# Running tables of a rank stage: one copy per step of eight chunks in place of one per chunk

### What is the reference?

```python
def _L3_gnn_ref(x, edge_index, edge_attr, u, batch, W1a, b1a, W1b, b1b, W2a, b2a, W2b, b2b):
    row, col = (edge_index[0], edge_index[1])
    h = jnp.concatenate([x[row], edge_attr], axis=1)
    h = jax.nn.relu(h @ W1a + b1a) @ W1b + b1b
    sums = jax.ops.segment_sum(h, col, num_segments=n_nodes)
    counts = jax.ops.segment_sum(jnp.ones((h.shape[0],), dtype=h.dtype), col, num_segments=n_nodes)
    agg = sums / jnp.clip(counts, 1.0)[:, None]
...
edge_index = jnp.stack([src, dst])
h = jnp.maximum(_layernorm(x, axis=-1), 0.0)
x = x + _L0_gnn_ref(h, edge_index, ...)
...
x = x + _L3_gnn_ref(h, edge_index, edge_attr_64, ...)
```

### What was edited?

The running table is no longer updated in place. At the start of a step PE writes the table into nine column regions of one PSUM bank with one matmul on a constant matrix (`carried`, which holds the identity for the low part and minus one unit for the carry) and a broadcast of the last region's copy. Then chunk c's counts are added by one matmul to regions c+1 to 8, and ACT copies all nine regions by one instruction. The eight look-ups of a step follow in a row, each with its own region. The carry is read by DVE straight from region 4 in the middle of `prepare`, and is added to all eight high tables by one instruction. The attribute products stand in a row and use three PSUM banks in turn, one for each half of a step, the counts per destination are a matmul of their own for each chunk, the per-chunk `keep_awake` is gone, and GpSimd waits for the rows of its own step by a count of two a step.

```diff
-        t_all = held[:, 256:256 + 4 * 32].bitcast(fp16)
-        t_sb = [[t_all[0:SPAN, 64 * (2 * k + c):64 * (2 * k + c) + TILES] for c in range(2)] for k in range(2)]
-        units, tile_of = (held[0:SPAN, 1000 + k:1001 + k] for k in range(2))
+        t_all = held[:, 1600:1600 + 2 * 224].bitcast(fp16)
+        t_sb = [t_all[:, 448 * k:448 * k + (BODY + 1) * TILES].rearrange("p (c n) -> p c n", n=TILES) for k in range(2)]
+        carried = held[:, 2060:2060 + P // 2].bitcast(fp16)
+        units, tile_of = (held[:, 1000 + k:1001 + k] for k in range(2))
         twice = held[0:TILES, 1008:1008 + SPAN]
-        carry_b = held[0:TILES, 1128:1192].bitcast(bf16)[:, 0:SPAN]
-        low, seen, over = (held[0:TILES, 1192 + 64 * k:1192 + 64 * k + TILES] for k in range(3))
+        low, over = (held[0:TILES, 1192 + 64 * k:1192 + 64 * k + TILES] for k in range(2))
         low_i, high_i = (held[0:TILES, 1384 + 64 * k:1384 + 64 * k + TILES].bitcast(i32) for k in range(2))
-        over_b = held[0:TILES, 1512:1544].bitcast(bf16)[:, 0:TILES]
...
-            ("vector", lambda e, _: e.tensor_scalar(carry_b, twice, float(-UNIT), None, op0=ALU.mult), 1),
+            ("vector", lambda e, _: e.memset(carried, 0.0), 1),
+            ("vector", lambda e, _: e.tensor_scalar(carried[0:TILES, 0:SPAN], twice, float(-UNIT), None, op0=ALU.mult), 1),
+            ("vector", lambda e, _: e.tensor_copy(carried[HALF:SPAN, 0:TILES], ident[HALF:SPAN, HALF:SPAN]), 1),
+            ("vector", lambda e, _: e.tensor_copy(carried[HALF:SPAN, HALF:SPAN], ident[HALF:SPAN, HALF:SPAN]), 1),
             ("vector", lambda e, _: e.memset(t_all, 0.0), 1),
-            ("vector", lambda e, _: e.tensor_copy(t_sb[0][0][0:TILES, :], high_i), 1),
-            ("vector", lambda e, _: e.tensor_copy(t_sb[0][1][0:TILES, :], high_i), 1),
+            ("vector", lambda e, _: e.tensor_copy(t_sb[0][0:TILES, 0:BODY, :], high_i.unsqueeze(1).broadcast_to([TILES, BODY, TILES])), 1),
             ("vector", lambda e, _: e.memset(units, 1.0), 1),
             ("vector", lambda e, _: e.memset(units[0:HALF, :], float(UNIT)), 1),
-            ("vector", lambda e, _: e.tensor_scalar(tile_of, iota_p[0:SPAN, :], float(HALF), None, op0=ALU.subtract), 1),
+            ("vector", lambda e, _: e.tensor_scalar(tile_of, iota_p[:, :], float(HALF), None, op0=ALU.subtract), 1),
             ("vector", lambda e, _: e.tensor_copy(tile_of[0:HALF, :], iota_p[0:HALF, :]), 1),
             ("tensor", lambda e, _: e.matmul(psum[:, 0, 0:256], lhsT=blank[:, 0:P], rhs=blank[:, 0:256], start=True, stop=True), 1),
-            ("tensor", lambda e, _: e.matmul(psum[0:SPAN, 0, 0:TILES], lhsT=twice, rhs=low, start=False, stop=True,
-                                             skip_group_check=True), 1),
-            ("scalar", lambda e, _: e.copy(t_sb[0][0][HALF:SPAN, :], psum[HALF:SPAN, 0, 0:TILES]), 1),
+            ("tensor", lambda e, _: e.matmul(psum[0:SPAN, 6, 0:TILES], lhsT=twice, rhs=low, start=True, stop=True), 1),
+            ("scalar", lambda e, _: e.copy(t_sb[1][HALF:SPAN, BODY, :], psum[HALF:SPAN, 6, 0:TILES]), 1),
...
-            turned = [room(BODY * P // 2).bitcast(fp16)[0:SPAN, :] for _ in range(2)]
+            turned = [room(BODY * P // 2).bitcast(fp16) for _ in range(2)]
...
-            def terms(k, c):
-                return psum[:, 3 + 2 * k + c // 4, (c % 4) * D:(c % 4 + PAIR) * D]
-
+            def half_bank(n, half):
+                return 3 + (2 * n + half) % 3
+
+            running = psum[:, 6, 0:(BODY + 1) * TILES].rearrange("p (c n) -> p c n", n=TILES)
             by_low = slice(2 * HALF + TILES + P, 2 * HALF + TILES + 2 * P)
-            by_dst, by_src, by_both = slice(0, SPAN), slice(2 * HALF, 2 * HALF + TILES), slice(2 * HALF, 2 * HALF + TILES + P)
+            by_dst, by_src, by_lane = slice(0, 2 * HALF), slice(2 * HALF, 2 * HALF + TILES), slice(2 * HALF + TILES, 2 * HALF + TILES + P)
...
-                        e.wait_ge(s_step, n + 1)
+                        if n >= 2:
+                            e.wait_ge(s_terms, n - 1)
                         e.dma_start(attr[n % 2], t["attr_pairs"][:, n * (SLOTS * P):(n + 1) * (SLOTS * P)]).then_inc(s_attr[n % 2], 16)
                         if n + 1 < STEPS:
                             load_drow(n + 1)
@@ -675,51 +676,54 @@
                         keep_awake(e, psum[:, 1 + n % 2, BODY * TILES:512], n < 2)
 
                     def one(i, k, n):
+                        e.wait_ge(s_early, n + 1)
+                        if n:
+                            e.wait_ge(s_table, n)
+                            e.wait_ge(s_carry, n)
+                        e.matmul(running, lhsT=carried, rhs=t_sb[1 - k][:, BODY:BODY + 1, :].broadcast_to([P, BODY + 1, TILES]),
+                                 start=True, stop=True)
+                        for c in range(BODY):
+                            last = e.matmul(running[:, c + 1:BODY + 1, :], lhsT=hot[k][:, c, by_dst],
+                                            rhs=hot[k][:, c, by_src].unsqueeze(1).broadcast_to([P, BODY - c, TILES]),
+                                            start=False, stop=True, skip_group_check=True)
+                        last.then_inc(s_update, 1)
+
+                        e.wait_ge(s_attr[k], 16 * i + 16)
+                        for c in range(0, BODY, PAIR):
+                            half, at = c // 4, c // PAIR * P
+                            if c % 4 == 0 and 2 * n + half >= 3:
+                                e.wait_ge(s_row, 2 * n + half - 2)
+                            last = e.matmul(psum[:, half_bank(n, half), c % 4 * D:(c % 4 + PAIR) * D], lhsT=attr[k][:, at:at + P],
+                                            rhs=W["edge"][:, :, :].rearrange("p c n -> p (c n)"), start=True, stop=True)
+                        last.then_inc(s_terms, 1)
+
                         e.wait_ge(s_hot, n + 1)
                         e.wait_ge(s_pick, n + 1)
-                        e.wait_ge(s_row, n + 1)
-                        e.wait_ge(s_attr[k], 16 * i + 16)
                         for c in range(BODY):
-                            if c % PAIR == 0:
-                                at = c // PAIR * P
-                                e.matmul(terms(k, c), lhsT=attr[k][:, at:at + P], rhs=W["edge"][:, :, :].rearrange("p c n -> p (c n)"),
-                                         start=True, stop=True)
-                            e.matmul(look(k)[:, c, :], lhsT=same[k][:, c, :], rhs=hot[k][:, c, by_src], start=True, stop=False)
-                            keep_awake(e, psum[:, 1 + k, BODY * TILES:512])
-                            e.wait_ge(s_table, BODY * n + c + 1)
+                            e.matmul(psum[:, 0, TILES:2 * TILES], lhsT=hot[k][:, c, by_lane], rhs=hot[k][:, c, 0:TILES], start=False, stop=True,
+                                     skip_group_check=True)
                             e.matmul(psum[:, 0, 192:192 + TILES], lhsT=hot[k][:, c, by_low], rhs=hot[k][:, c, by_src], start=False, stop=True,
                                      skip_group_check=True)
-                            update = e.matmul(psum[0:SPAN, 0, 0:TILES + P], lhsT=hot[k][:, c, by_dst], rhs=hot[k][:, c, by_both],
-                                              start=False, stop=True, skip_group_check=True)
-                            if c == BODY - 1:
-                                e.wait_ge(s_carry, n + 1)
-                                update = e.matmul(psum[0:SPAN, 0, 0:TILES], lhsT=carry_b, rhs=over_b, start=False, stop=True,
-                                                  skip_group_check=True)
-                            update.then_inc(s_update, 1)
-                            last = e.matmul(look(k)[:, c, :], lhsT=turned[k][:, c * P:(c + 1) * P], rhs=t_sb[k][c % 2],
-                                            start=False, stop=True)
+                            e.matmul(look(k)[:, c, :], lhsT=same[k][:, c, :], rhs=hot[k][:, c, by_src], start=c == 0, stop=False,
+                                     skip_group_check=True)
+                        e.wait_ge(s_table, n + 1)
+                        for c in range(BODY):
+                            last = e.matmul(look(k)[:, c, :], lhsT=turned[k][:, c * P:(c + 1) * P], rhs=t_sb[k][:, c, :],
+                                            start=False, stop=True, skip_group_check=True)
                         last.then_inc(s_step, 1)
                     rounds_of(STEPS // 2, steps(one))
 
                 @block.scalar
                 def _(e):
-                    e.sem_inc(s_row, 2)
-                    e.sem_inc(s_table, 1)
-
                     def one(i, k, n):
-                        for c in range(BODY):
-                            e.wait_ge(s_update, BODY * n + c + 1)
-                            if c == BODY // 2 - 1:
-                                e.copy(seen, psum[0:TILES, 0, 0:TILES]).then_inc(s_seen, 1)
```

(60 more changed lines are left out.)

### What does the profiler show before the change?

How to read it: one execution, slowest core, us unless ns; L and a number is a source line. 1 busy time by engine, 2 the same in 40 slices (tenths; PEclk the granted TensorE clock), 3 DMA queues, 4 the chain that set the end, 5 groups by cost and what they waited for, 6 DMA issues and landing times. The chain is left out here.

```text
span 9002.9 us, 128684 instructions
## 1 busy us (share of the span) xinstructions
PE 5898.6 (66%) x34171; PEld 3962.2 (44%) x34171; DVE 5984.3 (66%) x16408; ACT 2894.0 (32%) x6377; POOL 2852.7 (32%) x3176
## 2 busy tenths in 40 slices
PE   4565655655565456665677106886999977777769
PEld 3343433444344212222223106775445556666659
DVE  6666666666566459999766788998110247777769
ACT  0121222222222246775455106885000013333322
POOL 0455555555555447000000000000000035555555
PEclk9655555555555568998999558997999989998989
DMA  3222222222222596553997795763777867776777
GB/s 98 72 78 76 76 76 77 76 75 77 72 77 76 208 388 204 163 168 101 355 417 287 299 401 158 216 215 114 237 246 233 274 172 182 185 184 181 185 133 236
DMA packets 1051172, 1608.45 MB, mean 179 GB/s; under 512 B 112793, under 2 KB 700846, under 8 KB 1037052
## 3 DMA queue, kind: packets, MB, share of 16 engines
q1 hardware_dynamic: 764484, 1183.12, 40.2%
q0 software_dynamic: 111328, 277.62, 9.9%
q10 hardware_dynamic: 174682, 139.54, 5.7%
HBM read 1180.70 MB, written 419.13 MB: 178 GB/s over the span
## 5 line engine op out<-in xcount | busy, mean ns | idle before, releaser
L797 POOL DMA_INDIRECT bucketed<-arena,wide x1563 | 1537.1, 983 | 1472.3 <-issue 760.2
L2252 PE MATMUL psum<-wide,arena 128*128 x4160 | 841.8, 344 | 384.2 <-DVE arena L2303 260.0
L690 PE MATMUL psum<-arena 128*128 128x49 bf16 x1568 | 356.9, 228 | 1047.6 <-ACT wide L714 633.9
L2165 POOL DMA_INDIRECT arena<-table,src_i x832 | 808.3, 972 | 590.6 <-PE psum L2266 391.2
L965 PE MATMUL psum<-arena 128*128 128x512 bf16 x2304 | 713.1, 444 | 420.4 <-DVE arena L913 254.2
L714 ACT CAST wide<-psum 49x49 f16<-49x49 f32 x1568 | 313.2, 200 | 2094.6 <-remote 1002.6
L2252 PEld LDWEIGHTS psum<-wide,arena 128*128 128x128 f32 x4160 | 682.5, 219 | 532.6 <-issue 475.9
L685 PE MATMUL psum<-w_edge,arena 128*128 128x256 f32 x1568 | 877.0, 660 | 0.0
L2303 DVE TENSOR_SCALAR arena<-wide,tile_first 128x128 f32 x2080 | 562.1, 310 | 394.5 <-issue 165.9
L913 DVE TENSOR_SCALAR arena<-sums 128x512 bf16<-128x512 int16 x2304 | 801.6, 348 | 0.0
L2093 POOL DMA_DIRECT2D table<-wide x13 | 9.6, 738 | 2407.4 <-DVE wide L1992 2407.4
(11 more groups left out here) (500 smaller groups left out, 12852.4 us busy)
## 6 DMA issues: line engine op xcount, KB each, us to landing
arena<-halved SPq DMA_DIRECT2D x441, 384.0 KB, 3.8
arena<-adjacency SPq DMA_DIRECT2D x98, 1568.0 KB, 7.8
adjacency<-wide SPq DMA_DIRECT2D x588, 256.0 KB
arena<-adjacency SPq DMA_DIRECT2D x196, 640.0 KB, 3.9
arena<-bucketed POOLq DMA_DIRECT2D x208, 528.0 KB, 6.1
arena<-adjacency SPq DMA_DIRECT2D x111, 768.0 KB, 7.9
halved<-arena SPq DMA_DIRECT2D x147, 384.0 KB, 7.8
wide<-bucketed ACTq DMA_DIRECT2D x208, 256.0 KB
```

Source lines behind the costliest of these rows:

```text
L690: e.matmul(psum[:, 0, 192:192 + TILES], lhsT=hot[k][:, c, by_low], rhs=hot[k][:, c, by_src], start=False, stop=True, skip_group_check=True)
L797: e.indirect_dma_start(bucketed, bass.IndirectOffsetOnAxis(ap=places[k][0:size, c:c + 1], axis=0), rows[k][0:size, c, :], None).then_inc(s ...
L2165: e.indirect_dma_start(ring[:, k, c, :], None, table, bass.IndirectOffsetOnAxis(ap=src_i[:, chunk:chunk + 1], axis=0)).then_inc(s_got[k], 16)
L2252: e.matmul(flat[:, ds((chunk & 3) * 512 + 2048, P)], lhsT=hot[:, i % 8, :], rhs=table_in[:, ds(tile * P, P)], start=False, stop=True, skip ...
```

### What were the times without the change?

| | before |
|---|---|
| median of 3 timed runs | 8130.4 us (8123.66 to 8131.88) |
| span of the profiled execution | 9002.9 us |
| first and last start of the look-up matmul L690 (1,568 of them, 8 a step) | 241.1 and 3017.1 us |
| PE / DVE / ACT / POOL busy, whole span | 66% / 66% / 32% / 32% |
| mean granted TensorE clock, whole span | 0.780 of full speed |

### Faster or slower?

Run time went up by 0.52%.

| | before | after |
|---|---|---|
| timed runs, median | 8131.1 us (8123.66 to 8135.52, 4 runs) | 8171.2 us (8168.73 to 8177.62, 4 runs) |
| ratio after / before | | 1.0052 (95% interval 1.0038 to 1.0066) |
| span of the profiled execution | 9002.9 us | 8168.1 us |
| mean granted TensorE clock, profiled | 0.780 | 0.835 |

The change costs 40 us. The 835 us by which the two profiled spans differ are not a gain: the profiled execution of the kernel before was slower than its timed runs, that of the kernel after was not.

The account below looks back on a forecast made before the run. The prediction took DVE to bound the rank stage at 9.6 us a step, with GpSimd's 10.1 us as the limit if it held untraced. Net 0.3 us times 196 steps is 60 us: 8130 - 60 = 8070 us, range 7800 to 8145.

Parts of the forecast that it names:

- The long waits of ACT in the first profile: Rank stage: ACT waits 724 us of 2,000 for something remote before the table copy; taken as probably absent from timed runs.
- The 800 us that the first trace seemed to offer: Rank stage, profile at face value: eight handovers a step cut to one win up to 4.2 us a step; mostly disbelieved.
- DVE's 9.6 us a step: Rank stage step without a long ACT stall, from one carry matmul to the next; DVE busy but for 0.51 us.
- GpSimd's 10.1 us: Rank stage: eight scatters a step at 0.96 + 0.30 us, more than 9.6 us; might not hold without the profiler.
- The change gives DVE 0.3 us a step: Rank stage: DVE's 0.51 us wait for PE goes, the wider add costs at most 0.2 us; 60 us over 196 steps.
- If GpSimd binds, nothing moves: Rank stage: if the scatter pace holds in timed runs, time stays 8130 us; a result within 0.2% was given 0.27.
- The way to the other side: Rank stage: DVE's wait reappears at the PSUM carry read, wider add costs 0.2 us; 40 us slower; slower was given 0.13.

### Why was the prediction wrong?

The forecast was 8070 us, 60 us faster, with a range of 7800 to 8145; measured were 8171.2 us against 8131.1, ratio 1.0052 (1.0038 to 1.0066), 40 us slower.

The main cause: GpSimd's eight scatters set the pace of the rank stage both before and after the change, so the handovers that the change removes were hidden behind them, and after it the scatters and their gaps take 10.67 us a step in place of 10.39. Of these 0.28 us, 0.21 are scatters held back by DVE's 1,024-column mask instruction. Cut off behind the stage, the kernel took 2300.3 us before and 2352.5 us after, 52 us more; 0.28 us times 196 steps is 54 us.

Step by step:

- *The long waits of ACT in the first profile are probably not in the timed runs.* Right. In the profile of the kernel cut behind the stage they are gone, and a step takes 10.39 us where the first profile had 14.3. The 800 us that the first trace seemed to offer were not there to win.
- *Without such a stall the stage runs at DVE's 9.6 us a step, and GpSimd's 10.1 us may not hold in the timed runs.* This is the step that failed. Both numbers stood in the profile, and the larger one bounds the stage. I made the case in which it does not hold the likeliest. What misled me is that a 9.6 us step was seen at all: after one of those long stalls GpSimd had fallen idle (10.84 us), and DVE could run ahead of it for a step or two. Eight scatters at 0.96 + 0.30 us are 10.1 us; with 0.15 us a step of longer scatters and 0.16 us of longer gaps it is the 10.39 us measured. With six scatters in place of eight the cut kernel before took 138 us less (2162.4 us), so GpSimd did set the pace.
- *The change gives DVE 0.3 us a step.* Right in kind, too small in size. With six scatters in place of eight, so that GpSimd has time to spare, the change made the cut kernel 102 us faster (2162.4 to 2060.2), 0.52 us a step. The stretch from the start of the carry to the next large instruction of DVE fell from 1.26 to 0.75 us. The wait for PE went, and the carry's instructions hardly grew (0.72 to 0.75 us), since the wide add took 0.36 us and replaced two; I had allowed 0.2 us for that.
- *If GpSimd binds, nothing moves.* Also wrong: it took GpSimd's pace for a constant. A scatter beside DVE's 1,024-column mask instruction can be held back until that instruction has ended. After the change this happened in 83 of 131 steps with 0.47 us each, before it in 48 of 135 with 0.23 us. Making that instruction 0.74 us longer, by another form of it, made the scatter beside it 0.74 us longer, and the cut kernel took 131 us more; cutting it into eight pieces brought the scatters back to 0.96 us and won 22 us. This is near to what the Trainium skill says in "SBUF — State Buffer", section "Who interferes with whom": DVE and GpSimd share a pair of ports, and an instruction of DVE in a two-port mode holds it until it is done. The traces agree with such a hold (0.74 us more in the one, 0.74 us more in the other); they don't show the ports or the mode. The same section lets the engine that issues first have the pair; here a scatter that by the record started 0.06 us ahead of DVE's instruction still waited 0.47 us, and the measurement decides.
- *The way to the other side: DVE binds and its wait comes back, 8170 us.* The time is the measured one, the reason is not, so that the two agree is chance. In the profile after, DVE waits for scatters to land (182 us in 1,400), its new read of the carry from PSUM waits for nothing, and PE works 805 of 1,400 us where it worked 1,071 in the kernel before, cut behind the stage. PE's granted clock did not fall either: its mean from 600 to 2000 us was 0.63 of full speed in the cut kernel before and 0.68 in the cut kernel after.

What is shown is that GpSimd paces both, that the loss lies in this stage, and that its larger part (0.21 of 0.28 us a step) is scatters made longer beside DVE's mask instruction. Of the change's parts, making that instruction on 128 partitions in place of 113 is not what did it: made alone in the kernel before, cut behind the stage, they moved the time from 2300.3 to 2301.1 us, and taken back in the changed kernel they won 14 of the 52 us. The likeliest of the other parts is the new order of DVE's work: before, DVE ran into a wait for PE in every step (153.6 us in 135 steps), and the mask instruction met the scatters at many different phases; after, DVE waits only for scatters (186 us, in 75 of 131 steps), which may tie its phase to theirs, and the mask instruction starts 0.05 to 0.10 us after a scatter in 83 steps. This reading is taken from the traces and is not shown: a kernel with the mask instruction at another place in the order was not run. Open is also why the 22 steps of the kernel before that have this same phase lost nothing (0.02 us in the mean), though with the longer form of the instruction 8 of 10 such steps there were held back by 1.24 us, and why GpSimd's long gap once in 14 steps grew from about 1.9 us to 3.0 us and more.

### What carries over to other kernels?

Compare the busy time plus fixed gaps of every engine in the stage, in a profile whose span agrees with the timed runs, and take the largest as the floor until a run shows otherwise; removing handovers below that floor wins nothing. Where GpSimd issues the scatters that set the pace, a long DVE instruction beside them can be a cost, and which one is read from the length of the scatters beside it: 0.53 us of `tensor_scalar` made them longer here and 1.22 us of `tensor_tensor` with one input in PSUM did not. Look at where it starts against the scatters, and try shorter pieces (22 us here). Leave out a quarter of the pacing engine's work once: it shows what a change would be worth without that floor (here 102 us).

### What did the runs show of the hardware?

- A profiled execution can be 872 us longer than the timed ones with waits that the profile of the same stage in the cut kernel does not show (ACT for "remote", a releaser that the core's trace does not show, 724 us of 2,000); the cut kernel's span was 2296.9 us against 2300.3 us timed.
- A scatter held back by DVE's mask instruction ended 0.84 us after it, whether that was a `tensor_scalar` of 0.53 us (86 of 92 lengthened scatters) or a `scalar_tensor_tensor` of 1.27 us with both inputs in SBUF (all 123).
- None of the 297 scatters beside DVE's two `tensor_tensor` of 1.22 us, one input in PSUM, took more than 0.97 us (cut kernel after, 600 to 2000 us).
- The same phase of the two instructions cost 0.47 us in one kernel and 0.02 us in the other.
- A 128-column `tensor_scalar` from bf16 to fp16 took 0.31 us in the mean by the record, and eight in a row took 1.88 us, about 0.23 us each, where the 1,024-column one took 0.53 us.
